# Two cross-attention layers: row tiles for the maxima, four score banks, f32 output products and a new order

### What is the reference?

```python
def _L0_xattn_ref(hidden_states, traces, Wq, Aq, Bq, Wk, Ak, Bk, Wv, Av, Bv, Wo, Ao, Bo):
    ...
        return x @ W + SCALING * (x @ A @ B)
    ...
    q = _lora_linear(hidden_states, Wq, Aq, Bq).reshape(bsz, q_len, NH, HD)
    ...
    k = jnp.repeat(k, groups, axis=1)
    v = jnp.repeat(v, groups, axis=1)
    scores = jnp.einsum('bhqd,bhtd->bhqt', q, k) / jnp.sqrt(jnp.asarray(HD, q.dtype))
    attn = jax.nn.softmax(scores, axis=-1)
    context = jnp.einsum('bhqt,bhtd->bhqd', attn, v)
    ...
    out = _lora_linear(context, Wo, Ao, Bo)
    return hidden_states + out

def _L1_xattn_ref(x, q, k, v, masks, W_in, b_in, W_out, b_out):
    def _chunk_attn(q, k, v, masks, W_in, b_in, W_out, b_out):
        N, C, T = q.shape
        H, Dh = (NUM_HEADS, C // NUM_HEADS)
        nc = T // CHUNK
        ...
            t = t.transpose(0, 2, 1) @ W.T + b
        ...
        scores = jnp.einsum('bnqhd,bnkhd->bnhqk', qh, kh) * scale
        km = masks[:, 0, :].reshape(N, nc, CHUNK)
        scores = scores + jnp.where(km[:, :, None, None, :] > 0, 0.0, NEG)
        attn = jax.nn.softmax(scores, axis=-1)
        out = jnp.einsum('bnhqk,bnkhd->bnqhd', attn, vh).reshape(N, T, C)
        out = out @ W_out.T + b_out
        out = out.transpose(0, 2, 1) * masks
        return out
    out = _chunk_attn(q, k, v, masks, W_in, b_in, W_out, b_out) + x
    mu = jnp.mean(out, axis=2, keepdims=True)
    var = jnp.mean(jnp.square(out - mu), axis=2, keepdims=True)
    return (out - mu) * jax.lax.rsqrt(var + EPS)
x = _L0_xattn_ref(x, ctx_4096, ...)
x = _L1_xattn_ref(x, ctx_4096, ctx_4096, ctx_4096, mask_Bx1x4096_ff1, ...)
```

### Which lines change?

The rows of the second layer's heads are laid out by half (which four heads), then sequence. The q and k projections are cut into tiles of 64 rows by 32 columns. A maxima product of either layer uses 64 of the 128 rows, and two such products, one for each half of the rows, stand side by side and fill both `SN` banks; two chunks are done in one call. All score products of both pairs and both layers are written to four banks, with the eight 32x64 tiles of `scores1` in use for both pairs. Each `outputs0` product is a plain f32 one, and the splits of `wo`, `o0` and `Bo` into high and low parts go. Scores are placed between the quarters of the first layer's query projection, the second layer's attention of both pairs comes ahead of the first layer's scores, and both pairs end on VectorE.

```diff
-        ST1_UNITS, ST0_UNITS = (0, 2 * NC), NC
...
+        ST1_UNITS, ST0_UNITS = (0, NC), (2 * NC, 2 * NC + UNITS0)
+
+        SCORES = [ST[0], PR[0], ST[1], PR[1]]
+        Q0 = PV[1]
+        VALUES1 = [[PV[0], PV[0]], [PV[1], PV[0]]]
+        VALUES0 = [SN, PR]
+        LOW_O = [SN[1], PR[1]]
+        OUT1 = [SN[0], PV[1]]
+        OUT0 = [[ST[0], ST[0]], [ST[1], PV[0]]]
...
             def project_qk1(j):
 
                 if j:
-                    pe.wait_ge(dv_fold, 2)
+                    pe.wait_ge(ac_q1, 1)
+                    pe.wait_ge(ac_k1, 1)
                 for m in range(2):
-                    mm((PR, PV)[j][m][:], w1_sb[:, m], cn_sb[:, j], **ONE_MM).then_inc(pe_qk1, 1)
...
+                    bank = (PR, PV)[m]
+                    for e in range(2):
+                        for n in range(2):
+                            for half in range(2):
+                                g = 2 * half + (n ^ e)
+                                last = mm(bank[e][g * QD:(g + 1) * QD, 0:QUAD],
+                                          w1_sb[half_rows(n), m, (2 * half + n) * QD:(2 * half + n + 1) * QD],
+                                          cn_sb[half_rows(n), j, e * QUAD:(e + 1) * QUAD], **ONE_MM)
+                        last.then_inc(pe_qk1, 1)
...
-            def maxima1(j, c):
-
-                unit = SN1_UNITS[j] + c
+            def maxima1(j, two):
+
+                unit = SN1_UNITS[j] + 2 * two
...
-                free_sn(unit)
-                for hp in range(2):
-                    mm(SN[unit % 2][:, hp * 256:(hp + 1) * 256],
-                       qm1h[:, j, c, 2 * hp:2 * hp + 2, :].rearrange("p h q -> p (h q)"),
-                       kb1h[:, j, :, c * CH:(c + 1) * CH], start=(hp == 0), stop=False)
-                for hp in range(2):
-                    last = mm(SN[unit % 2][:, hp * 256:(hp + 1) * 256], negc_sb[j],
-                              mask1[:, :, c * CH:(c + 1) * CH].unsqueeze(2).to_broadcast([P, 2, 2, CH]),
-                              start=False, stop=(hp == 1))
-                last.then_inc(pe_sn, 1)
...
-            def maxima0(j, u):
-
-                unit, b, rp = SN0_UNITS + j * UNITS0 + u, u // 2, u % 2
-                if u == 0:
-                    pe.wait_ge(ac_q0h, 2)
-                    pe.wait_ge(po_kb0, 2 * j + 2)
-                free_sn(unit)
-                mm(SN[unit % 2][:], q0h[:, 2 * j + b, 2 * rp:2 * rp + 2, :].rearrange("p r q -> p (r q)"),
-                   kb0h[j][:, b].rearrange("p g t -> p (g t)"), **ONE_MM).then_inc(pe_sn, 1)
...
+                if unit:
+                    pe.wait_ge(dv_mx, unit)
+                for i in range(2):
+                    c = 2 * two + i
+                    for s in range(2):
+                        rows = half_rows(s)
+                        mm(SN[s][:, i * 256:(i + 1) * 256], qm1h[rows, j, c].rearrange("p h q -> p (h q)"),
+                           kb1h[rows, j, :, c * CH:(c + 1) * CH], start=(i == 0), stop=False)
+                for i in range(2):
+                    c = 2 * two + i
+                    for s in range(2):
+                        rows = half_rows(s)
+                        last = mm(SN[s][:, i * 256:(i + 1) * 256], folds_sb[rows, j, :],
+                                  mask1[rows, :, c * CH:(c + 1) * CH].unsqueeze(1).to_broadcast([S, 2, 2, CH]),
+                                  start=False, stop=(i == 1))
+                        if i:
+                            last.then_inc(pe_sn, 1)
+
+            def maxima0(j, rp):
+
+                unit = SN0_UNITS + 4 * rp + 2 * j
+                pe.wait_ge(ac_q0h, rp + 1)
+                pe.wait_ge(po_kb0, 2 * j + 2)
+                pe.wait_ge(dv_mx, unit)
+                for b in range(2):
+                    for s in range(2):
+                        rows = half_rows(s)
+                        last = mm(SN[s][:, b * 256:(b + 1) * 256],
+                                  q0h[rows, 2 * j + b, 2 * rp:2 * rp + 2, :].rearrange("p r q -> p (r q)"),
+                                  kb0h[rows, j, b].rearrange("p g t -> p (g t)"), start=(b == 0), stop=(b == 1))
+                        if b:
+                            last.then_inc(pe_sn, 1)
...
+            def scores1(j, four):
...
+                tiles = [(2 * n + odd, odd, slice((2 * half + n) * QD, (2 * half + n + 1) * QD),
                           slice((half ^ odd) * CH, ((half ^ odd) + 1) * CH))
                          for odd in range(2) for n in range(2) for half in range(2)]
...
             def outputs0(j, cols):
 
-                pe.wait_ge(ac_o0h, j + 1)
-                pe.wait_ge(po_o0l, j + 1)
-                pe.wait_ge(po_wol, 2)
+                pe.wait_ge(ld_wo, 16)
+                pe.wait_ge(ld_bo, 16)
                 if j == 0:
-                    pe.wait_ge(ac_ex, ST1_UNITS[1] + NC)
-                elif cols.start == 0:
-                    pe.wait_ge(ac_y, 1)
-                else:
-                    pe.wait_ge(dv_n1, 6)
-                o = OUT0[j + cols.start // HALF][:, cols]
+                    pe.wait_ge(ac_ex, ST0_UNITS[1] + UNITS0)
+                o = OUT0[j][cols.start // HALF][:, cols]
                 for r in range(REP):
-                    oh = o0h[:, j, r].rearrange("p b q -> p (b q)")
-                    ol = o0l[:, j, r].rearrange("p b q -> p (b q)")
-                    mm(o, oh, woh[:, r, cols], start=(r == 0), stop=False)
-                    mm(o, oh, wol[:, r, cols], start=False, stop=False)
-                    mm(o, ol, woh[:, r, cols], start=False, stop=False)
...
+                    mm(o, o0[:, j, r].rearrange("p b q -> p (b q)"), wo_sb[:, r, cols], start=(r == 0), stop=False)
+                pe.wait_ge(ac_low, 3 + j)
+                mm(o, low_o[:, j * P:(j + 1) * P], bo_sb[:, cols], start=False, stop=True).then_inc(pe_o0, 1)
...
             project_qk1(1)
+            maxima1(0, 2)
+            project_v1(1)
             maxima1(0, 3)
-            maxima1(0, 4)
             pe.wait_ge(ld_wkv, 16)
             project_k0()
-            maxima1(0, 5)
             project_v0(0)
-            maxima1(0, 6)
             project_v0(1)
-            maxima1(0, 7)
             pe.wait_ge(ld_x, 16)
             low_rank(1, ST[1][:, TOKENS:2 * TOKENS], xT_sb)
-            pe.wait_ge(ac_v1, 4)
+            turn_maxima1(0)
             project_q0(0)
             maxima1(1, 0)
+            scores1(0, 0)
             maxima1(1, 1)
             project_q0(1)
-            turn_maxima1(0, ST[1])
+            values1(0, 0)
             maxima1(1, 2)
+            scores1(0, 1)
             maxima1(1, 3)
-            pe.wait_ge(dv_v0, 4)
-            project_v1(1, PR[0])
-            pe.wait_ge(ac_kb0, 2)
             project_q0(2)
-            maxima1(1, 4)
-            maxima1(1, 5)
+            values1(0, 1)
+            maxima0(0, 0)
             project_q0(3)
-            pe.wait_ge(dv_q0, 1)
-            scores1(0, 0)
-            maxima1(1, 6)
-            maxima1(1, 7)
-            scores1(0, 1)
-            maxima0(0, 0)
+            maxima0(1, 0)
+            turn_maxima1(1)
+            scores1(1, 0)
             maxima0(0, 1)
-            values1(0, 0)
-            scores1(0, 2)
-            maxima0(0, 2)
-            maxima0(0, 3)
-            values1(0, 1)
-            scores1(0, 3)
-            pe.wait_ge(ac_v1, 8)
-            turn_maxima1(1, PR[0])
-            maxima0(1, 0)
+            values1(1, 0)
             maxima0(1, 1)
-            values1(0, 2)
-            pe.wait_ge(ac_mt, 2)
+            scores1(1, 1)
+            values1(1, 1)
             turn_maxima0(0)
-            maxima0(1, 2)
-            maxima0(1, 3)
-            values1(0, 3)
-            scores0(0, 0)
             turn_maxima0(1)
-            scores0(0, 1)
+            outputs1(0, 0)
+            scores0(0)
+            outputs1(0, 1)
+            scores0(1)
             values0(0, 0)
-            wide_scores0()
             values0(0, 1)
-            wide_scores1(0)
+            outputs1(1, 0)
+            outputs1(1, 1)
             values0(1, 0)
             values0(1, 1)
-            wide_scores1(1)
-            wide_values1(0, 0)
-            wide_values1(0, 1)
-            low_rank_out()
-            wide_values1(1, 0)
-            outputs1(0, 0)
-            outputs1(0, 1)
-            wide_values1(1, 1)
+            low_rank_out(0)
             outputs0(0, slice(0, H))
-            outputs1(1, 0)
-            outputs1(1, 1)
+            low_rank_out(1)
             outputs0(1, slice(0, HALF))
-            outputs1(1, 2)
             outputs0(1, slice(HALF, H))
...
+            def max1(j, two):
+
+                for s in range(2):
+                    dve.wait_ge(pe_sn, SN1_UNITS[j] + 2 * two + s + 1)
+                    v.tensor_reduce(m1[:, j, :, s, :, 2 * two:2 * two + 2].rearrange("p a n c -> p c a n"),
+                                    SN[s][:].rearrange("p (c a n t) -> p c a n t", c=2, a=2, t=CH), AX_X,
```

(223 more changed lines are left out.)

541 lines of the change are left out of this document (195 added, 346 removed).

### Where does the old version spend its time?

How to read it: one execution, slowest core, us unless ns; L and a number is a source line. 1 busy time by engine, 2 the same in 40 slices (tenths; PEclk the granted TensorE clock), 3 DMA queues, 4 the chain that set the end, 5 groups by cost and what they waited for, 6 DMA issues and landing times.

```text
span 84.3 us, 2163 instructions; the slowest of 8 cores (80.3 to 84.3 us)
## 1 busy us (share of the span) xinstructions
PE 71.6 (85%) x886; PEld 51.5 (61%) x886; DVE 51.8 (61%) x98; ACT 39.3 (47%) x79; POOL 40.1 (48%) x64
## 2 busy tenths in 40 slices
PE   5999989999979999999999966796684999979500
PEld 5943565689668898856766633442544878669400
DVE  0236199497553283607756999933928669998850
ACT  2411798983010149036765665409074793130330
POOL 7889606915479960000607960550042038663830
PEclk9999999999999999999999999858999999999975
DMA  0989999999994000000000000000000000000015
GB/s 2 269 171 219 301 320 280 237 367 341 263 254 108 15 0 0 8 0 0 0 8 0 0 12 0 0 4 0 0 8 0 8 0 0 4 0 8 0 46 203
DMA packets 3994, 7.28 MB, mean 86 GB/s; under 512 B 392, under 2 KB 2316, under 8 KB 3856
## 3 DMA queue, kind: packets, MB, share of 16 engines
q1 hardware_dynamic: 3824, 7.00, 28.9%
q10 hardware_dynamic: 160, 0.14, 0.5%
HBM read 6.62 MB, written 0.52 MB: 85 GB/s over the span
## 4 chain that ended last, share of the span: by engine, by line
PE 64%; DVE 16%; ACT 7%; issue 6%; POOL 2%; POOLq 1%; DVEq 1%; ACTq 0%
PE sn L459 5%; PE st L557 5%; PE sn L687 5%; PE sn L463 4%; PE st L435 4%; DVE wo_sb L1205 4%; PE pr L435 4%; PE pr L385 4%; ACT wq_sb L858 4%; PE sn L475 3%; PE pv L585 3%; PE st L601 3%; PE st L615 2%; PE pr L423 2%; DVE rec L1184 2%
## 5 line engine op out<-in xcount | busy, mean ns | idle before, releaser
L1139 DVE TENSOR_REDUCE m<-sn 128x8 f32<-128x512 f32 x16 | 10.6, 686 | 11.4 <-PE sn L463 11.4
L967 POOL TENSOR_TENSOR qm<-q,consts_sb 128x1024 f32<-128x1024 f32 x4 | 7.5, 1893 | 3.3 <-ACT q L797 3.3
L459 PE MATMUL sn<-kb1h,qm1h 128*128 128x256 f32 x32 | 8.3, 342 | 0.3 <-DVE kb1h L1110 0.3
L1011 POOL TENSOR_TENSOR o0l<-o,o0h 128x512 fp32r<-128x512 f32 x2 | 2.6, 1276 | 11.5 <-ACT o0h L873 11.5
L858 ACT ACTIVATE p_more<-st 128x512 f32<-128x512 f32 x8 | 4.5, 597 | 5.9 <-PE sn L618 3.4
L858 ACT ACTIVATE wq_sb<-st 128x512 f32<-128x512 f32 x10 | 5.5, 594 | 3.1 <-PE st L604 1.6
L1147 DVE TENSOR_REDUCE m<-sn 128x8 f32<-128x512 f32 x8 | 5.2, 686 | 2.5 <-PE sn L475 2.3
L1005 POOL TENSOR_TENSOR wol<-wo_sb,woh 128x1024 fp32r<-128x1024 f32 x2 | 4.7, 2358 | 3.6 <-ACT woh L835 3.6
L1184 DVE RECIPROCAL rec<-pr 128x256 f32<-128x256 f32 x2 | 3.5, 1758 | 4.6 <-PE pr L633 4.6
L463 PE MATMUL sn<-mask,folds_sb 128*128 128x256 bf16 x32 | 6.3, 278 | 0.0
L459 PEld LDWEIGHTS sn<-kb1h,qm1h 128*128 128x128 f32 x32 | 5.1, 190 | 1.7 <-issue 0.8
(11 more groups left out here) (218 smaller groups left out, 191.8 us busy)
## 6 DMA issues: line engine op xcount, KB each, us to landing
wq_sb<-in_wq SPq DMA_DIRECT2D x2, 512.0 KB, 11.5
wo_sb<-in_wo SPq DMA_DIRECT2D x1, 1024.0 KB, 16.9
cn_sb<-in_cn SPq DMA_DIRECT2D x2, 256.0 KB, 5.6
cT_sb<-in_cT SPq DMA_DIRECT2D x1, 512.0 KB, 7.1
wkv_sb<-in_wkv SPq DMA_DIRECT2D x1, 512.0 KB, 8.8
xT_sb<-in_xT SPq DMA_DIRECT2D x1, 512.0 KB, 9.1
lora_b_sb<-in_lora_b SPq DMA_DIRECT2D x2, 256.0 KB, 13.1
xn_sb<-in_xn SPq DMA_DIRECT2D x2, 256.0 KB, 13.8
```

The source lines that it names most:

```text
L459: mm(SN[unit % 2][:, hp * 256:(hp + 1) * 256], qm1h[:, j, c, 2 * hp:2 * hp + 2, :].rearrange("p h q -> p (h q)"), kb1h[:, j, :, c * CH:(c ...
L967: g.tensor_tensor(dst, src.unsqueeze(2).to_broadcast(shape), sel.unsqueeze(1).unsqueeze(3).to_broadcast(shape), ALU.mult).then_inc(done, 1)
L1139: v.tensor_reduce(m1[:, j, c].rearrange("p h b -> p (h b)"), SN[unit % 2][:].rearrange("p (m t) -> p m t", t=CH), AX_X, ALU.max).then_inc( ...
```

### What were the times without the change?

| | |
|---|---|
| median of 3 runs | 89.31 us (86.14 to 94.61) |
| the profiled execution's own time | 86.14 us |
| its span on the slowest core | 84.3 us (80.3 to 84.3 over the cores) |
| TensorE (PE) busy | 71.6 us, 85% |
| VectorE (DVE) busy | 51.8 us, 61% |
| ScalarE (ACT) busy | 39.3 us, 47% |
| GpSimd (POOL) busy | 40.1 us, 48% |
| share of the chain that ended last | PE 64%, DVE 16%, ACT 7%, issue 6% |

### What was predicted before the run?

TensorE was taken to set the pace until about 49 us, then TensorE, ScalarE and VectorE wait in turn. 86.1 - 7.5 + 2.0 (output) + 2.0 (waits) - 0.5 (last chain) = 82.1, said as 82.5 us with further handovers; range 79.0 to 87.5.

### What happened to the run time?

Run time went up by 5.7%.

The changed kernel took 90.87 us (median of 4; 89.81 to 91.01) beside 87.72 us for the kernel before (median of 4; 85.41 to 94.61): 1.057 times as long, 95% interval 1.041 to 1.073. Timed a second time, it took 90.87 us (88.04 to 91.03), ratio 1.044 (1.023 to 1.065). The ratios count only executions in which neither die was slowed, of the kernel before those of 85.41 and 86.14 us the first time, and since the changed kernel had none of these the second time, the first one decides. It is slower.

The account below looks back on a forecast made before the run.

Parts of the forecast that it names:

- all new waits on VectorE: Mid-kernel, TensorE waits because maxima banks fill and free together and normalisations stand between maxima on VectorE: 2 us more.
- The prediction's own counter-case: Mid-kernel waits lower the clock: half the f32 output at half speed (4.3 us more), waits 4 us; 88.5 us; slower 0.15.
- The saving on the maxima: Half-row maxima products side by side on TensorE halve their time: 3.7 us saved in the second layer, 1.3 in the first.
- Scores and output products: First pair's scores with eight tiles instead of four save 2.5 us; f32 output products at the path's end add 2.0 us.
- The q and k projections: TensorE's q and k projections keep their passes, four tiles at once: no gain.

### Why was the prediction wrong?

The forecast was 82.5 us; the kernel took 90.87.

- **Main cause: waits in mid-kernel that send TensorE to half clock.** The prediction's sum put all new waits on VectorE at 2 us and held no term for the clock. On core 7, the last to end, TensorE waited 2.6 us for a normalisation that empties the bank of the first pair's values, then 3.0 us for a copy of the first layer's queries, queued behind another normalisation. Behind the first wait the granted clock averaged 0.79 from 42 to 50 us, behind the second 0.50 from 54 to 62 us, half of 2.4 GHz, so that a call of the second layer's value products, 1.03 us at full speed, took 1.93 to 2.03. With 100 products of zeros put into these waits, and no wait removed, the clock stayed at 1.00 there and the kernel took 85.92 us: 4.9 us less, and level with the kernel before (ratio 0.991, interval 0.968 to 1.014). Between the last cores of the two profiled executions the difference is 5.4 us: 4.2 from the first product of the first layer's query projection on, where the zeros stand (62.6 us on core 7 and 58.4 on core 0), and 1.2 ahead of it, which the zeros can't have brought. With VectorE's order altered so that most of the second wait goes, the kernel took 86.77 us. The Trainium skill, in "TensorE: Matmul & The Clock Gate", section "HAM oscillation — how this bites in real kernels", says that TensorE can be throttled again while it waits for data and then starts the next tile cold. This case's rows agree, with VectorE in the place of the DMA: a clock of 0.50 behind the wait of 3.0 us.
- **The prediction's own counter-case named the clock, in the wrong place.** In it the new waits let the clock fall and the f32 output products run at half speed, for 88.5 us. They ran at full speed (3.7 us for four of 512 columns); what ran slow was the query projection, the values and the transposes between 42 and 65 us. Its 88.5 us was nearer than the forecast, but the range ended at 87.5.
- **The saving on the maxima was too large, and came without the handover.** The forecast halved 0.47 us a chunk on the second layer and 0.67 us a pair of products on the first, 5.0 us in all. A second-layer call for two chunks took 0.66 to 0.78 us instead of 0.94, also where no wait stood ahead of it (0.66 to 0.71), and a first-layer pair 0.43 to 0.48 us at full speed. That is 2.0 to 3.2 us saved over eight and four calls, an estimate from these durations. Before the change too, a chunk's first products took 0.43 us right behind products of another tile shape and 0.23 to 0.29 behind their own, and now nearly every call of 64 rows stands behind another shape; no run tests that as the reason. Besides, three to five pairs of reductions, 1.21 to 1.29 us each, came onto a core's chain that ended last. With products of zeros and with reductions of 0.42 us instead of 0.69, the kernel took 82.69 us, 3.2 less than with the zeros alone: about 1.9 us of handover, and the rest because the clock no longer fell behind the first reductions either. That this lies near the forecast is no merit of it: this run's maxima aren't the true ones.
- **Scores and output products were sized rightly.** Four chunks of scores take 1.27 us (two times 1.24 before). The ten f32 products took 8.9 us against 8.6 forecast. Leaving a quarter of the sum out took 1.4 us off the kernel.
- **The q and k projections were misjudged the other way.** The forecast saw no gain from 64x32 tiles, with four tiles at once; eight ran at once, and at full speed a pair's two projections took 1.02 us where they had taken 1.72. Part of it was lost again: behind the second pair's projections TensorE waited 0.45 us for VectorE's reductions (core 0).
- **The start was left out.** Core 7 ran its first products at half speed and was 3.6 us behind core 0 at the first product of the query projection. With 64 warm-up products instead of 36 the kernel took 88.44 us. The kernel before starts unevenly too and wasn't run with more warm-up, so this is a cost, but not shown to be one of the change.

### What carries over to other kernels?

When products get cheaper on an engine that paced the kernel, go through each of its remaining waits in program order, and look at what stands ahead of the awaited instruction in the other engine's queue: here a copy of 0.7 us sat behind a normalisation of 3.5 us. Price such a wait twice, for itself and for the half clock that can follow it. Before a rewrite, filling the waits with products of zeros tells in one run how much the clock costs behind those waits; look at the clock ahead of them too, and count each core's time from a product that stands behind the start.

Two banks that are filled by one call are one buffer, not two: count the consumer's full time into each call unless other work of the same length stands between.

### What did the runs show of the hardware?

- The fall of the clock doesn't follow the wait at a fixed place. On core 0 of the changed kernel the values behind the wait of 2.61 us still ran in 1.10 us, and only those behind the next, 3.05 us, took 1.94; on cores 3, 4 and 7 products slowed down behind the first wait. Shorter waits near the start can go with it too: in the run with the zeros, cores 1 and 5 waited 1.05 and 1.06 us for the first reductions, and behind that four maxima products took 0.51 us on core 1 and 0.80 on core 5.
- From 10 to 18 us of the changed kernel the record's granted clock read 1.00 on cores 7 and 0 alike, while the same four maxima products took 0.80 us on core 7 and 0.50 us on core 0. On such a core the durations tell the speed at the start, not that column.
- One call of q and k tiles, 16 instructions of 64x32, took 0.85 to 1.03 us at half speed and 0.43 to 0.59 us at full speed. It holds eight f32 products of 256 columns, and a single one on the whole array takes about 0.43 us in these traces: eight tiles of this shape ran side by side.
